# Two attention stages: head-sized states in one, inverse denominators taken through memory in the other

### Which function is being tuned?

```python
def _L2_attn_ref(x, Wq, Wk, Wv, Wo, Wg, Wog, Wd, bd, norm_w):
    ...
    log_decay = -jax.nn.softplus(x @ Wd.T + bd)
    gate = jax.nn.sigmoid((x @ Wg.T).reshape(b, s, H, DH))
    # per head: s_t = exp(g_t) * s_{t-1} + (k_t * gate_t)^T v_t ;  o_t = q_t s_t
    out = _gla_scan(q, k * gate, v, log_decay).reshape(b, s, HID)
    out = out * jax.lax.rsqrt(jnp.mean(out * out, -1, keepdims=True) + eps) * norm_w
    return (out * jax.nn.sigmoid(x @ Wog.T)) @ Wo.T

def _fastmax_causal_p1(q, k, v):
    q, k = q / (largest norm of a q of this head), k / (largest norm of a k)
    kv = jnp.cumsum(k[..., :, None] * v[..., None, :], axis=2)
    num = jnp.cumsum(v, axis=2) + jnp.einsum('bhnd,bhnde->bhne', q, kv)
    den = jnp.arange(1, n + 1) + jnp.einsum('bhnd,bhnd->bhn', q, jnp.cumsum(k, axis=2))
    return num / den[..., None]
```

### What does the change do?

In the gated stage the key-value products are made per head, two 64x64 blocks side by side, the states hold 64 columns instead of 128, and the mask and its VectorE pass go; chunk 0's products now open the sums of their buffer. VectorE's states read the products in PSUM, and the buffer is given back after the last state. In the first-order stage the inverse denominators of all but the last pair of each sequence are stored to DRAM by four transfers, loaded back spread over 64 partitions per head by two, and GpSimd multiplies the output by them. The last pair of each sequence still goes through TensorE and VectorE. The loop on SyncE is unrolled.

```diff
@@ gated stage
-        same = m.sb("same", [P, P])
-        kv = m.sb("kv", [P, CH - 1, P])
-        st = m.sb("st", [P, CH, P])
+        st = m.sb("st", [P, CH, DL])
@@ gated stage, TensorE
                         for c in range(CH - 1):
-                            ins = nc.tensor.matmul(chunks(x)[:, c, :], kd[:, c, :], va[:, c, :], start=True, stop=True)
+                            for j in range(2):
+                                hj = slice(DL * j, DL * j + DL)
+                                ins = nc.tensor.matmul(x[hj, c * DL:(c + 1) * DL], kd[:, c, hj], va[:, c, hj], start=True, stop=True)
...
-                        pe.wait_ge(stated, n + 1)
+                        pe.wait_ge(read["kv"], n + 1)
...
+                        for j in range(2):
+                            hj = slice(DL * j, DL * j + DL)
+                            nc.tensor.matmul(chunks(x)[hj, 0, :], va[:, 0, hj], bc[par][j][:, 0, :], start=True, stop=False,
+                                             skip_group_check=True)
                         for c in range(1, CH):
-                            nc.tensor.matmul(chunks(x)[:, c, :], st[:, c, :], qd[par][:, c * P:(c + 1) * P],
-                                             start=c in (1, CH // 2), stop=False, skip_group_check=True)
-                        for c in range(CH):
+                            for j in range(2):
+                                hj = slice(DL * j, DL * j + DL)
+                                nc.tensor.matmul(chunks(x)[hj, c, :], st[hj, c, :], qd[par][hj, c * P:(c + 1) * P],
+                                                 start=c == CH // 2, stop=False, skip_group_check=True)
+                        for c in range(1, CH):
                             for j in range(2):
...
@@ gated stage, VectorE
-                    V.tensor_tensor(kv[:], chunks(X[BUF["kv"]])[:, 0:CH - 1, :], over(same[:], CH - 1), ALU.mult).then_inc(read["kv"], 1)
+                    kv = X[BUF["kv"]]
                     past(dve, mm["out"], n)
                     for c in range(1, CH):
...
-                        ins = V.scalar_tensor_tensor(st[:, c, :], st[:, c - 1, :], bp[par][:, c * P - 1:c * P], kv[:, c - 1, :], ALU.mult, ALU.add)
-                        ins.then_inc(st_step if c < CH - 1 else stated, 1)
+                        ins = V.scalar_tensor_tensor(st[:, c, :], st[:, c - 1, :], bp[par][:, c * P - 1:c * P], kv[:, (c - 1) * DL:c * DL],
+                                                     ALU.mult, ALU.add)
+                        ins.then_inc(st_step if c < CH - 1 else read["kv"], 1)
@@ first-order stage, SyncE
+            def spread_inverse(n):
+
+                k = n - n // NP
+                sp.wait_ge(den_inv, n + 1)
+                if k >= 2:
+                    sp.wait_ge(inv_loaded[k % 2], 32 * (k // 2))
+                for u in range(4):
+                    sp.dma_start(inv_dram[k % 2][:, u * QW:(u + 1) * QW], rd[32 * u:32 * u + 2, :]).then_inc(inv_stored, 16)
+                sp.wait_ge(inv_stored, 64 * (k + 1))
+                if k >= 2:
+                    sp.wait_ge(weighed, k - 1)
+                for j in range(2):
+                    sp.dma_start(inv_rows[k % 2][DL * j:DL * j + DL, :], inv_dram[k % 2][j:j + 1, :].broadcast_to([DL, T])).then_inc(inv_loaded[k % 2], 16)
+
+            for n in range(NI):
+                if n + 2 < NI:
+                    sp.wait_ge(mm["v"], n + 1)
+                    weights(n % 2, (n + 2) % NP)
+                if n and not last_pair(n - 1):
+                    spread_inverse(n - 1)
@@ first-order stage, TensorE
-                    past(pe, over_read, n)
+                    past(pe, den_read, n)
...
+                if has_this and last_pair(n):
                     pe.wait_ge(den_inv, n + 1)
                     for u in range(4):
                         ins = nc.tensor.matmul(X[1][:, u * QW:(u + 1) * QW], spread_of[:, u, :], rd[:], start=True, stop=True)
@@ first-order stage, VectorE
                     dve.wait_ge(mm["den"], n + 1)
-                    past(dve, mm["over"], n)
+                    past(dve, inv_stored, (n - (n // NP if isinstance(n, int) else b)) * 64)
...
+                if has_this and last_pair(n):
                     dve.wait_ge(out_read, n + 1)
-                    dve.wait_ge(mm["over"], n + 1)
+                    dve.wait_ge(mm["over"], n // NP + 1)
                     V.tensor_tensor(zn, zn, chunks(X[1]), ALU.mult).then_inc(over_read, 1)
@@ first-order stage, GpSimd
+                if has_this and not last_pair(n):
+                    bb = n // NP if isinstance(n, int) else b
+                    pool.wait_ge(out_read, n + 1)
+                    at = (par + bb) % 2
+                    pool.wait_ge(inv_loaded[at], (half + (0 if bb and not par else 1)) * 32)
+                    zn = z[:, bass.ds(n % NP if isinstance(n, int) else n - bb * NP, 1), :].rearrange("p o n -> p (o n)")
+                    nc.gpsimd.tensor_tensor(zn, zn, inv_rows[at][:], ALU.mult).then_inc(weighed, 1)
```

More of the change, by code:

```diff
@@ L2293, in gated_linear_attention_stage @@
         q_copied, bp_exp, d_exp = m.sem("q_copied"), m.sem("bp_exp"), m.sem("d_exp")
-        ct_copied, d_less, d_cut, stated, st_step = m.sem("ct_copied"), m.sem("d_less"), m.sem("d_cut"), m.sem("stated"), m.sem("st_step")
+        ct_copied, d_less, d_cut, st_step = m.sem("ct_copied"), m.sem("d_less"), m.sem("d_cut"), m.sem("st_step")
         squared, sq_added, sum_mm, mean_read, inverted = m.sem("squared"), m.sem("sq_added"), m.sem("sum_mm"), m.sem("mean_read"), m.sem("inverted")
@@ L2309, in weights @@
                              A[f"{name}_w"][bass.ds(hp, 1), :, :].rearrange("o p n -> p (o n)")).then_inc(w_loaded[par], 16)
-            for dst, src in ((extra[:], A[f"{name}_extra"]), (same[:], A["same64"]), (tri[:], A["tri_add"]),
+            for dst, src in ((extra[:], A[f"{name}_extra"]), (tri[:], A["tri_add"]),
                              (wo[:], A[f"{name}_wo"].rearrange("h p n -> p h n"))):
@@ L2498, in _ @@
                                      ALU.mult, ALU.add).then_inc(summed, 1)
-            dve.wait_ge(loaded, 64)
+            dve.wait_ge(loaded, 48)
             V.tensor_tensor(wo[:], wo[:], along(extra[:], D), ALU.mult).then_inc(wo_normed, 1)
@@ L2516, in turn @@
                     dve.wait_ge(mm["kv"], n + 1)
-                    V.tensor_tensor(kv[:], chunks(X[BUF["kv"]])[:, 0:CH - 1, :], over(same[:], CH - 1), ALU.mult).then_inc(read["kv"], 1)
+                    kv = X[BUF["kv"]]
                     past(dve, mm["out"], n)
                     for c in range(1, CH):
-                        if c == 1:
-                            dve.wait_ge(read["kv"], n + 1)
-                        else:
+                        if c > 1:
                             dve.wait_ge(st_step, n * (CH - 2) + c - 1)
-                        ins = V.scalar_tensor_tensor(st[:, c, :], st[:, c - 1, :], bp[par][:, c * P - 1:c * P], kv[:, c - 1, :], ALU.mult, ALU.add)
-                        ins.then_inc(st_step if c < CH - 1 else stated, 1)
+                        ins = V.scalar_tensor_tensor(st[:, c, :], st[:, c - 1, :], bp[par][:, c * P - 1:c * P], kv[:, (c - 1) * DL:c * DL],
+                                                     ALU.mult, ALU.add)
+                        ins.then_inc(st_step if c < CH - 1 else read["kv"], 1)
                 foremost = isinstance(n, int) and n == -1
@@ L2641, in first_order_attention_stage @@
         z = m.sb("z", [P, NP, T])
+        inv_rows = [m.sb(f"inv_rows{n}", [P, T]) for n in range(2)]
+        inv_dram = [nc.dram_tensor(f"{name}_inv{n}", (2, T), F32, kind="Internal").ap() for n in range(2)]
         X = [m.ps(f"X{n}", [P, 2 * CW]) for n in range(4)]
@@ L2644, in first_order_attention_stage @@
         SMALL = X[3][:, CW:2 * CW]
+        last_pair = lambda n: isinstance(n, int) and n % NP == NP - 1
         mm = {n: m.sem(f"{n}_mm") for n in ("q", "kv", "k", "s", "v", "norm", "v_part", "den", "small", "kt", "spread", "out", "over")}
@@ L2652, in first_order_attention_stage @@
         biased = m.sem("biased")
+        inv_stored, weighed = m.sem("inv_stored"), m.sem("weighed")
+        inv_loaded = [m.sem(f"inv{n}_loaded") for n in range(2)]
         halves = lambda x: [x[:, c * CW:(c + 1) * CW] for c in range(2)]
@@ L2698, in turn @@
                     pe.wait_ge(out_read, n)
-                    pe.wait_ge(over_read, n)
+                    pe.wait_ge(over_read, n // NP)
+                    pe.wait_ge(weighed, n - n // NP)
                     for u in range(HALF):
@@ L2875, in turn @@
                     dve.wait_ge(mm["den"], n + 1)
-                    past(dve, mm["over"], n)
+                    past(dve, inv_stored, (n - (n // NP if isinstance(n, int) else b)) * 64)
+                    if isinstance(n, int) and n == NP:
+                        dve.wait_ge(mm["over"], 1)
                     V.tensor_tensor(rd[:], X[1][:, 0:QW], count[:], ALU.add).then_inc(den_read, 1)
```

(1 more changed line is left out.)

### Where does the old version spend its time?

How to read it: one execution, slowest core, us unless ns; L and a number is a source line. 1 busy time by engine, 2 the same in 40 slices (tenths; PEclk the granted TensorE clock), 3 DMA queues, 4 the chain that set the end, 5 groups by cost and what they waited for, 6 DMA issues and landing times. The chain is left out here.

```text
span 2688.2 us, 37393 instructions
## 1 busy us (share of the span) xinstructions
PE 2423.9 (90%) x14725; PEld 1682.2 (63%) x14725; DVE 1398.6 (52%) x2363; ACT 944.7 (35%) x1801; POOL 495.3 (18%) x422
## 2 busy tenths in 40 slices
PE   6987778789999799889999998889999799999988
PEld 4665655323327678756667667756776567777764
DVE  8996979388853511155655553641110455455443
ACT  4453657336672133243432341312111322122132
POOL 3442320220011144210100011122221311001010
PEclk8998989879999799989999998689999899999889
DMA  3003100264420166323221320312330300000000
GB/s 116 1 1 105 69 32 1 49 159 66 76 41 14 60 246 228 143 77 101 78 89 43 91 67 7 130 30 106 106 88 32 103 19 18 13 19 12 1 34 32
DMA packets 77661, 181.51 MB, mean 68 GB/s; under 512 B 16935, under 2 KB 41128, under 8 KB 71945
## 3 DMA queue, kind: packets, MB, share of 16 engines
q1 hardware_dynamic: 64596, 126.74, 16.5%
q0 software_dynamic: 10368, 50.01, 5.5%
q10 hardware_dynamic: 2542, 2.62, 0.3%
HBM read 149.51 MB, written 25.43 MB: 65 GB/s over the span
## 5 line engine op out<-in xcount | busy, mean ns | idle before, releaser
L1660 PE MATMUL L_ffn_h_ps<-L_ffn_xgT,L_ffn_w 128*128 128x512 f32 (+2 forms) x992 | 230.7, 389 | 3.4 <-DVE L_ffn_xgT L1743 1.4
L1672 PE MATMUL L_ffn_y_ps<-L_ffn_w,L_ffn_h 128*128 128x256 f32 x1008 | 222.5, 380 | 4.8 <-issue 3.9
L1718 ACT ACTIVATE L_ffn_h<-L_ffn_h_ps,L_ffn_w 128x640 f32<-128x640 f32 (+2 forms) x184 | 101.5, 552 | 346.5 <-PE L_ffn_h_ps L1660 344.8
L1672 PEld LDWEIGHTS L_ffn_y_ps<-L_ffn_w,L_ffn_h 128*128 128x128 f32 x1008 | 189.7, 190 | 33.1 <-issue 8.3
L1660 PEld LDWEIGHTS L_ffn_h_ps<-L_ffn_xgT,L_ffn_w 128*128 128x128 f32 x992 | 153.0, 191 | 80.5 <-issue 64.2
L542 DVE TENSOR_REDUCE L_attn_neg<-L_attn_Y 128x1 f32<-128x512 f32 (+3 forms) x304 | 179.9, 652 | 30.8 <-PE L_attn_Y L416 30.7
L512 ACT ACTIVATE L_attn_room<-L_attn_Y 128x1024 f32<-128x1024 f32 (+1 forms) x192 | 145.6, 812 | 60.9 <-PE L_attn_Y L466 60.6
L1752 DVE TENSOR_TENSOR L_ffn_yg<-L_ffn_y_ps,L_ffn_w 128x256 f32<-128x256 f32 x63 | 26.7, 424 | 223.5 <-PE L_ffn_y_ps L1672 223.5
L1743 DVE COPY L_ffn_xgT<-L_ffn_t_ps 128x256 f32<-128x256 f32 x63 | 24.5, 420 | 210.2 <-PE L_ffn_t_ps L1647 210.2
L416 PE MATMUL L_attn_Y<-L_attn_K,L_attn_Q 104*128 104x512 bf16 (+3 forms) x384 | 111.0, 356 | 13.4 <-DVE L_attn_neg L542 12.0
L1793 POOL DMA_INDIRECT token_outputs<-L_ffn_yg,puts x63 | 61.9, 982 | 322.7 <-DVE L_ffn_yg L1752 322.7
(11 more groups left out here) (591 smaller groups left out, 5058.8 us busy)
## 6 DMA issues: line engine op xcount, KB each, us to landing
L_ffn_w<-in_L_ffn_w SPq DMA_DIRECT2D x8, 2180.0 KB, 8.8
L_attn_bc<-decays SPq DMA_DIRECT2D x32, 512.0 KB, 6.1
L_attn_bp<-decays SPq DMA_DIRECT2D x32, 256.0 KB, 7.0
L_attn_Q<-L_attn_q_parts SPq DMA_DIRECT2D x48, 128.0 KB, 4.1
L_attn_K<-L_attn_k_parts SPq DMA_DIRECT2D x48, 128.0 KB, 6.4
L_attn_first_w<-in_L_attn_w SPq DMA_DIRECT2D x8, 640.0 KB, 4.0
L_attn_w<-in_L_attn_w SPq DMA_DIRECT2D x8, 640.0 KB, 4.1
L_attn_v_all<-zero SPq DMA_DIRECT2D x1, 4096.0 KB, 22.9
```

The source lines that it names most:

```text
L1660: ins = nc.tensor.matmul(h_ps[f % 2][:, lo // CW, 0:hi - lo], w1[g % NB][:, kt, f * P:(f + 1) * P], xgT[u][:, kt, lo:hi], start=kt == 0, s ...
L1672: ins = nc.tensor.matmul(y_ps[k % 2][:], h[:, f, t * P:(t + 1) * P], w2[g % NB][:, f, :], start=f == 0, stop=f == FT - 1)
L1718: nc.scalar.activation(h[:, f, 0:n], h_ps[f % 2][:].rearrange("p c n -> p (c n)")[:, 0:n], func, bias=b1[g % NB][:, f:f + 1]).then_inc(sem ...
```

### How long did it take before?

| | |
|---|---|
| median of three runs | 2678.41 us (2675.18 to 2681.13) |
| the profiled execution: own time, span | 2690.0 us, 2688.2 us |
| TensorE matmul (PE) busy | 2423.9 us (90%) |
| TensorE weight load (PEld) busy | 1682.2 us (63%) |
| VectorE (DVE) busy | 1398.6 us (52%) |
| ScalarE (ACT) busy | 944.7 us (35%) |
| GpSimd (POOL) busy | 495.3 us (18%) |
| gated stage, turns | about 1195 to 1623 us of the span |
| first-order stage, turns | about 2142 to 2523 us of the span |

### What was predicted before the run?

TensorE was taken to bound both stages; 10 us (gated turns), 1.5 us (first gated turn) and 24 us (first-order stage) sum to about 35 us saved, giving 2644 us, with 2635 to 2660 us holding it 8 times in 10.

### Faster or slower?

Change in run time: -1.2%.

The changed kernel takes 2651.07 us (median of four runs, 2642.03 to 2660.84); the kernel before, four runs beside it, 2679.77 us. The ratio on record is 0.9876, 95% interval 0.9856 to 0.9896, so the change saves 33 us (28 to 39 us): 0.0124 of 2679.77 us. The two medians alone differ by 28.7 us, within that interval. The two profiled executions have spans of 2688.2 and 2659.1 us.

A forecast was written before the change was run, and what follows sets the result against it.

The forecast's parts named there:

- 10 us from the gated turns: Gated stage: 0.80 us less for key-value products, less 0.15 us for changes of form, net about 0.6 us in 16 turns.
- The spreading product counts in full: First-order stage, TensorE: 1.83 us between starts goes from 14 of 16 turns, 25.6 us, or about 24 if a weight load shows.
- The round trip through memory runs behind the next turn: First-order stage: transfers and GpSimd's multiplication, some 2.3 us a turn, hold up nothing on TensorE before the sequence's end.
- The strongest way to a slower end: First-order stage: GpSimd late, TensorE waits some 4 us in 14 turns, 56 us lost, 2699 us; slower by over 0.2%: 0.03.
- Key-value products side by side save 0.80 us a turn: Gated stage, TensorE: key-value products made head by head take 1.03 us a turn in place of 1.83 us.
- Changes of form may cost 0.15 us a turn: Gated stage, TensorE: changes of form between groups of products may cost another 0.15 us a turn.
- The state products keep their time: Gated stage, TensorE: 1.72 us in 14 passes against 1.75 us in 28 head-sized ones.
- VectorE's relief counts only in the first turn: Gated stage: mask and wider state adds leaving VectorE shorten only the first turn, where TensorE waits for states, 1 to 2 us.
- Giving the product buffer back later costs nothing: Gated stage: the later return of the product buffer costs nothing, since two projections lie before its next use.

### Why was the prediction right, and which of its terms were off?

The prediction was 2644 us, with a range of 2635 to 2660 us, and put the saving at about 35 us: 10 us from the gated turns, 1.5 us from the gated stage's first turn and 24 us from the first-order stage. The kernel took 2651.07 us, inside the range, and by the ratio of before and after the saving is 33 us (28 to 39 us). The main cause is that TensorE, which is busy for over 95% of both stages, lost work from its stream: above all the product that spread the inverse denominators, 1.83 us in each of 14 turns. That the sum came so close is in part luck: the gated turns were put at twice their gain (5 us and not 10), the first-order stage gave 26 us and not 24, and the 1.5 us were there, but in another turn than the forecast had them.

**The spreading product counts in full (forecast 24 to 25.6 us): right.** The first-order turn went from 23.48 to 21.76 us, and with the first-order stage alone changed the kernel saved 25 us (ratio 0.9906, 0.9878 to 0.9934). With the product put back on TensorE, unread, and all else as after the change, the turn was 23.49 us again and 9 us were left of the 33. A turn gains 1.72 us and not 1.83, since the projection that now follows the output products takes 3.64 us to the next group where it took 3.53 before; the lower figure of the forecast, 24 us, had allowed for such a loss.

One gain was not in the sum: the last turn. It has no next projection to hide a wait, so before the change its key-value products stood waiting for VectorE to weigh the output of the turn before. The waits view of TensorE in the first-order stage before (2142 to 2523 us):

```profile
PE L_attn_X L2728 <- DVE L_attn_st L2860: 1.9, 1, 1.9
PE L_attn_X L2716 <- DVE L_attn_z L2904: 1.5, 1, 1.5
PE L_attn_X L2716 <- DVE x_tok L2979: 0.9, 1, 0.9
```

The columns are the waiting group, what released it, the total, the number and the longest, in us. The middle line, 1.5 us, is gone after the change, and the step to the last turn fell from 21.59 to 18.02 us, 3.57 us where other turns gained 1.72. With the spreading product put back that step took 20.06 us: 1.53 of the 3.57 us thus come from the wait for VectorE alone. Thirteen steps of 1.72 and one of 3.57 make 26 us, which is also what the traces show from the first to the last key-value products of the stage (379 to 353 us).

**The round trip through memory runs behind the next turn: right.** The strongest way to a slower end, GpSimd so late that TensorE waits 4 us a turn, did not happen. The waits view of GpSimd after the change:

```profile
POOL L_attn_prod L2948 <- DVE L_attn_qs L2921: 247.6, 16, 49.7
POOL L_attn_z L2955 <- DMA L_attn_inv_rows<-L_attn_inv: 43.6, 14, 3.9
```

GpSimd does wait for the transfers, 43.6 us over 14 turns, but it still waits 247.6 us for VectorE before its products for the denominators: it is done early. TensorE waits for neither. GpSimd's multiplication takes 2.36 us; the forecast had some 2.3 us from a row that gives 2.2 (39.51 us in 18 spans), which changes nothing in the sum.

**Key-value products side by side save 0.80 us a turn: too large.** The busy times of 1.83 and 1.03 us were right, but busy times overlap the next group. From start to start the groups take 1.67 and 0.97 us, a saving of 0.70. The Trainium skill, "TensorEngine Tiling (Array Packing)", section "Overview", has a factor of up to two for a small dimension of at most 64; here it is 1.67 to 0.97 us, 1.7.

**Changes of form may cost 0.15 us a turn: this is the term that was mis-sized.** They cost 0.37 us; no row stood behind the 0.15. The state products keep their time, as forecast (1.65 us in 128x128 blocks, 1.68 us in 64x64 blocks). But before the change the key-value products, the three projections behind them and the state products all had 128x128 blocks, and up to the v projection the shape changed twice: to 128x64 for the products within a chunk, and back. After it, TensorE goes from 128x64 (key-value products) to 128x128, 128x64, 64x64, 128x64 and back to 128x128: five changes. From the start of the three projections to the v projection it takes 13.85 us before and 14.22 us after. With the state products put last, four changes, it is 14.07 us. So one change fewer with the same passes gave 0.15 us, and the three that came with the change cost 0.12 us each, if they share the 0.37 us equally. The 0.11 us that the projection behind the output products lost in the first-order stage fits: there the block shape now changes in front of it, from 128x64 to 128x128, where the spreading product had 128x128 too. The Trainium skill says on the page "TensorEngine Tiling (Array Packing)", section "Tiling Modes": "Changing tiling mode (not just tile) drains the TensorE". The time lost at each change, 0.11 to 0.15 us, agrees with it; the draining itself is not seen in the trace.

So a steady gated turn gained 0.33 us and not 0.6: 15 turns give 5.0 us, and all 16 were forecast to give 10.

**VectorE's relief counts only in the first turn (forecast 1 to 2 us): right in size, wrong in place.** VectorE lost the mask of 1.08 us, and its seven state adds went from 2.68 to 2.17 us. In the steady turns none of that shows: with the gated stage alone changed the kernel saved 7 us (ratio 0.9974, 0.9961 to 0.9987), and not the 25 us that relief in every turn would have given. In the first turn TensorE does not wait for the states at all. It waits for VectorE's `kd`, the weighted keys, ahead of the key-value products, 4.6 us before and 5.2 us after. From those products to the next ones it takes 27.70 and 28.87 us in two traces with the gated code of before and 26.95 to 28.67 us in four with the changed one, so a gain there is not shown. The wait for the states is in the last turn, which has no next projections to cover it. The waits views of TensorE over the gated stage, before and after:

```profile
PE L_attn_X L2383 <- DVE L_attn_kd L2566: 4.6, 1, 4.6
PE L_attn_X L2400 <- DVE L_attn_st L2524: 4.6, 1, 4.6
```

```profile
PE L_attn_X L2383 <- DVE L_attn_kd L2571: 5.2, 1, 5.2
PE L_attn_X L2401 <- DVE L_attn_st L2528: 3.7, 1, 3.7
```

 From the last key-value products to the first output product behind them it takes 6.43 us before and 4.72 us after, 1.71 us less. With the 5.0 us of the other turns that makes 6.7 us, which agrees with the 7 us.

**Giving the product buffer back later costs nothing: right.** In the steady gated turns TensorE waits only for ScalarE's `og`, the output gate, some 0.44 us a turn before and after.

### What carries over to other kernels?

Where TensorE is busy nearly all the time, price a change by the start-to-start time of each group in its stream, as busy times overlap. Work moved to an engine with room cost TensorE nothing here, as its result was not needed within the turn. Smaller blocks side by side pay where the group gets shorter (1.67 to 0.97 us), but not for their own sake: each change of block shape cost 0.11 to 0.15 us here, so groups of one shape are best put next to each other. Look at the turns without a next turn as well, since a wait that the steady turns hide stands open there: in both stages the last turn gained more than the others (1.71 us against 0.33, and 3.57 us against 1.72).

### What did the runs show of the hardware?

- In a turn of 25.76 us, reordering the same float32 passes to have one change of TensorE's block shape fewer gave 0.15 us. Three changes more cost 0.37 us, and a projection behind a group of another shape took 3.64 us where it took 3.53 behind one of its own.
- For 128 moving columns, two 64x64 blocks side by side took as long as the one 128x128 block that they replace (1.68 against 1.65 us in a turn), so going head by head brought nothing there; the key-value products, whose moving columns went from 128 to 64, became 1.7 times as fast (1.67 to 0.97 us).
- To spread 8 rows of 256 values through DRAM over 128 partitions of 1,024 values took 6.9 us from the first issue of the stores (2240.34) to GpSimd's start (2247.22). The loads were issued 2.0 us after the stores of 2 KB, which they wait for, and the loads of 256 KB landed 3.8 us after their issue (median).
